# A transformer-like chain on one core: x hats made by TensorE and ScalarE, TensorE's branch turned round, one bias add moved

## The edit

The x hats of a tap are no longer read from DRAM. `sel` gets nine more blocks that copy a tap's x position (in three bfloat16 parts) to all 128 partitions; TensorE spreads it with two products of 512 columns into shared banks (`spread_x`), ScalarE takes Abs of each and one Relu over 1024 columns into the same buffer `hx` (`hats_x`). Taps 0 and 1 stand at the first two chunks, tap k+2 behind half 2k+1. SyncE's x loads and their waits go. On TensorE all 18 halves stand ahead of the flag; the arm for near offsets is now the first one, `mid0` and its sides stand in both arms, and the far arm lies between the near arm and the first attention. On VectorE both halves of the values' bias are added behind the first maximum.

```diff
@@ HX_AT, shared_banks @@
-LAST_HALVES = 10
+HX_AT = placed(0, [0, 1] + [UNITS + 4 * k + 3 for k in range(TAPS - 2)], G_HOOKS)
+            for k in HX_AT[n]:
+                take(p, [("hx", k, 0), ("hx", k, 1)])
@@ sync @@
-                for q in range(4):
-                    sp.dma_start(hx[k % 2][HW * q:HW * (q + 1), PAD:PAD + N],
-                                 hats[HW * (TAPS + k):HW * (TAPS + k + 1), PAD:PAD + N]).then_inc(sem(f"hx_in{k % 2}"), 16)
...
-                if not later(at(m, 1, 0)):
-                    sp.wait_ge(sem("prob_zero"), 1)
-                else:
-                    sp.wait_ge(sem("prob_T"), at(m, 32, 0))
-                for k in range(2):
-                    load_hx(m, k)
...
-                if n % 2 and k + 2 < TAPS:
-                    sp.wait_ge(sem("hat_ready"), at(m, HALVES, n + 1))
-                    load_hx(m, k + 2)
@@ tensor @@
+            def spread_x(m, n):
+                for k in HX_AT[n]:
+                    for h in range(2):
+                        bank = SHARED[image(m), "hx", k, h]
+                        claim(bank)
+                        pe.matmul(psum[bank], sel[:, (HATS + k) * P:(HATS + k + 1) * P], offs[:, h * 512:(h + 1) * 512],
+                                  start=True, stop=True).then_inc(sem("x_spread"), 1)
...
                 for u in range(UNITS):
                     if u == 0:
                         pe.wait_ge(sem("gn0_xn"), at(m, 1, 1))
+                        pe.wait_ge(sem("offs_split"), at(m, 3, 3))
+                    spread_x(m, u)
                     chunk(m, u)
...
                         chunk(m, UNITS * (k // 3 + 1) + n % 6)
+                    spread_x(m, UNITS + 2 * n + 1)
                     side(UNITS + 2 * n + 1)
-                for n in range(LAST_HALVES):
+                for n in range(HALVES):
                     sampled_half(n)
                 pe.wait_ge(sem("far_known"), at(m, 1, 1))
                 flag = pe.value_load(isfar[0:1, 0:1], min_val=0, max_val=1)
-                with pe.If(flag > 0):
-                    for n in range(LAST_HALVES, HALVES):
-                        sampled_half(n)
+                with pe.If(flag < 1):
+                    pe.drain().then_inc(sem("far_used"), len(FAR))
+                    pe.drain().then_inc(sem("far_z_ready"), UNITS)
+                    projections()
                     after_arms = dict(uses)
+                with pe.Else():
+                    uses.update(before_arms)
                     for u, (k, c) in enumerate(FAR):
...
                         far_sample(k, c).then_inc(sem("far_used"), 1)
-                with pe.Else():
-                    uses.update(before_arms)
-                    for n in range(LAST_HALVES, HALVES):
-                        sampled_half(n)
+                    projections()
                     assert uses == after_arms
-                    pe.drain().then_inc(sem("far_used"), len(FAR))
-                    pe.drain().then_inc(sem("far_z_ready"), UNITS)
...
+                def projections():
+                    for step in range(MID0_STEPS):
+                        mid0(m, step)
+                        g_side(CONV_HOOKS + step)
@@ scalar @@
+            def hats_x(m, n):
+                for k in HX_AT[n]:
+                    to = hx[k % 2][:, PAD:PAD + N]
+                    if k >= 2:
+                        act.wait_ge(sem("hat_ready"), at(m, HALVES, 2 * k - 2))
+                    elif later(at(m, 1, 0)):
+                        act.wait_ge(sem("prob_T"), at(m, 32, 0))
...
+                    for h in range(2):
+                        bank = SHARED[image(m), "hx", k, h]
+                        act.wait_ge(sem("x_spread"), at(m, 2 * TAPS, 2 * k + h + 1))
+                        released(act.activation(to[:, 512 * h:512 * h + 512], psum[bank], ACT.Abs, bias=const("xneg")), bank)
+                    act.drain()
+                    act.activation(to, to, ACT.Relu, bias=1.0, scale=-1.0).then_inc(sem("hx_made"), 1)
             def sampling(m, side):
                 for u in range(UNITS):
+                    hats_x(m, u)
                     keep_chunk(m, u)
...
                         keep_chunk(m, UNITS * (n // 6 + 1) + n % 6)
+                    hats_x(m, UNITS + 2 * n + 1)
                     side(UNITS + 2 * n + 1)
@@ vector @@
-                        dve.wait_ge(sem(f"hx_in{k % 2}"), 64 * at(m, TAPS // 2 + 1 - k % 2, k // 2 + 1))
+                        dve.wait_ge(sem("hx_made"), at(m, TAPS, k + 1))
...
-                    if a == 0 and j < 2:
-                        bank = SHARED[image(m), "v1", j]
-                        dve.wait_ge(sem("v1"), at(m, 2, j + 1))
-                        released(dve.tensor_tensor(vt[:, 4 * j:4 * j + 4, :], tiled(bank), over_tiles(const("bv1"), 4), ALU.add), bank)
-                        dve.drain().then_inc(sem("v1_kept"), 1)
+                    if a == 0 and j == 0:
+                        for h in range(2):
+                            bank = SHARED[image(m), "v1", h]
+                            dve.wait_ge(sem("v1"), at(m, 2, h + 1))
+                            released(dve.tensor_tensor(vt[:, 4 * h:4 * h + 4, :], tiled(bank), over_tiles(const("bv1"), 4), ALU.add), bank)
+                            dve.drain().then_inc(sem("v1_kept"), 1)
```

More of the change, by code:

```diff
@@ L327, in build @@
         start_cols = ecols["ident"][0]
-        sel = sb("sel_sb", [96, HATS * P], BF16)
+        sel = sb("sel_sb", [96, (HATS + TAPS) * P], BF16)
         count = sb("count_sb", [P, 2 * P], BF16)
@@ L593, in load_image @@
                 sp.dma_start(ximg, x[image(m)].rearrange("c h w -> c (h w)")).then_inc(sem("x_loaded"), 16)
-            def load_hx(m, k):
-                for q in range(4):
-                    sp.dma_start(hx[k % 2][HW * q:HW * (q + 1), PAD:PAD + N],
-                                 hats[HW * (TAPS + k):HW * (TAPS + k + 1), PAD:PAD + N]).then_inc(sem(f"hx_in{k % 2}"), 16)
             def load_hy(m, n):
@@ L622, in next_hats @@
             def next_hats(m, n):
-                k = n // 2
-                if n % 2 and k + 2 < TAPS:
-                    sp.wait_ge(sem("hat_ready"), at(m, HALVES, n + 1))
-                    load_hx(m, k + 2)
                 if n + SLOTS < HALVES:
@@ L940, in chunk, with sampling @@
                 last.then_inc(sem("z_ready"), 1)
-            def sampling(m, side):
+            def sampling(m, side, projections):
                 opened = set()
@@ L1288, in period @@
                 side = g_sides(m, p, rear, layer3, gating, nothing, nothing, experts)
+                g_side = side
+                def projections():
+                    for step in range(MID0_STEPS):
+                        mid0(m, step)
+                        g_side(CONV_HOOKS + step)
                 if front:
-                    sampling(m, side)
+                    sampling(m, side, projections)
                 else:
-                    for n in range(CONV_HOOKS):
+                    for n in range(G_HOOKS):
                         side(n)
[L1294 to L1297, removed]
                 side = x_sides(m, p, layer3, gating, nothing, nothing, experts, nothing, nothing, start, tail)
@@ L1366, in keep_chunk @@
                 act.drain().then_inc(sem("z_kept"), 1)
+            def hats_x(m, n):
[5 more added lines that the diff above has]
+                        act.wait_ge(sem("prob_T"), at(m, 32, 0))
+                    else:
+                        act.wait_ge(sem("xs_zero"), 64)
+                        act.wait_ge(sem("hats_zero"), 16 * HATS)
+                    for h in range(2):
[4 more added lines that the diff above has]
+                    act.activation(to, to, ACT.Relu, bias=1.0, scale=-1.0).then_inc(sem("hx_made"), 1)
             def sampling(m, side):
                 for u in range(UNITS):
+                    hats_x(m, u)
                     keep_chunk(m, u)
@@ L2196 @@
     early, late = layout()
-    sel = np.zeros((96, HATS, P), ml_dtypes.bfloat16)
+    sel = np.zeros((96, HATS + TAPS, P), ml_dtypes.bfloat16)
+    for k in range(TAPS):
+        for q in range(3):
+            sel[32 * q + 2 * k + 1, HATS + k, :] = 1
     for n in range(NOFF):
```

## What the kernel has to compute

```python
x = x + deform_conv2d(group_norm(x))          # 3x3, offsets from a conv of its input
x = x + Wo(attention(group_norm(x)) + group_norm(x))   # 1024 x 1024 over pixels
t = tokens(x)
t = t + attention2(layer_norm(t))             # with a fixed log bias
t = t + top2_of_8_experts(layer_norm(t))
t = t + linear_attention(layer_norm(t))       # "layer 3"
t = t + top2_of_8_experts(layer_norm(t))
x = image(t)
```

## Where the time went without the edit

| what | us |
|---|---|
| median of three runs | 2285.36 |
| the profiled execution's own time | 2275.91 |
| its span | 2274.1 |
| TensorE busy | 1854.9 (82%) |
| VectorE busy | 1491.0 (66%) |
| ScalarE busy | 1039.0 (46%) |
| DMA issues of x hats (`prob<-hats`) | 288 of 128 KB |
| DMA issues of y hats (`dist<-hats`) | 576 of 128 KB |

### One profiled run, no edit

One profiled execution on the slowest core, in us unless ns is written; L12 is line 12 of the kernel. 1 busy time (PEld: TensorE's weight loads), 2 busy tenths in 40 slices (PEclk: granted clock), 3 DMA queues, 4 the chain that ended last, 5 costly groups with the idle time before them and its releaser, 6 DMA issues.

```text
span 2274.1 us, 36010 instructions
## 1 busy us (share of the span) xinstructions
PE 1854.9 (82%) x11024; PEld 1478.1 (65%) x11024; DVE 1491.0 (66%) x3473; ACT 1039.0 (46%) x1789; POOL 571.8 (25%) x535
## 2 busy tenths in 40 slices
PE   4778869796988879897888879897898878959749
PEld 1565748575867667675766667675766657746636
DVE  2357645777667866777667876677667865685463
ACT  3134226532755245832746245841746336624323
POOL 0000030314232413243231513243231423233030
PEclk8889989998999989998999989998999979979969
DMA  7910874176465845577455846588455846531500
GB/s 256 205 38 33 179 182 120 65 167 174 134 184 159 197 133 166 179 178 200 126 171 155 197 146 178 159 187 211 118 174 155 194 132 182 147 104 64 152 28 10
DMA packets 259913, 337.53 MB, mean 148 GB/s; under 512 B 29552, under 2 KB 191840, under 8 KB 259424
## 3 DMA queue, kind: packets, MB, share of 16 engines
q1 hardware_dynamic: 243648, 297.70, 49.2%
q0 software_dynamic: 14336, 29.39, 4.6%
q10 hardware_dynamic: 1696, 7.66, 0.9%
HBM read 267.56 MB, written 67.08 MB: 147 GB/s over the span
## 4 chain that ended last, share of the span: by engine, by line
PE 32%; issue 20%; DVE 17%; ACT 7%; DMA 6%; SPq 6%; POOL 5%; DVEq 4%; ACTq 2%; POOLq 0%
PE pair L951 5%; POOL gotten L811 4%; PE pair L1088 3%; DMA dist<-hats 3%; PE pair L1258 2%; PE pair L1248 2%; PE pair L938 2%; PE pair L1138 2%; DVE dist L1683 2%; ACT L1461 2%; SPq L603 2%; PE pair L1150 2%; ACT L1433 2%; PE pair L898 1%; ACT hidden_sb L1461 1%
## 5 line engine op out<-in xcount | busy, mean ns | idle before, releaser
L951 PE MATMUL pair<-dist,thirds 128*128 128x256 f32 (+6 forms) x1440 | 297.2, 358 | 86.4 <-issue 52.1
L951 PEld LDWEIGHTS pair<-dist,thirds 128*128 128x128 f32 x1440 | 258.3, 204 | 135.3 <-issue 74.2
L1088 PE MATMUL pair<-vt,dist 128*128 128x128 f32 x2048 | 264.8, 285 | 34.6 <-DVEq L1786 28.8
L1088 PEld LDWEIGHTS pair<-vt,dist 128*128 128x128 f32 x2048 | 250.4, 199 | 56.6 <-DVEq L1786 44.2
L811 POOL DMA_INDIRECT gotten<-ys,row x224 | 240.4, 1073 | 122.8 <-issue 65.8
L1461 ACT ACTIVATE hidden_sb<-pair,wring 128x128 f32<-128x128 f32 x644 | 184.8, 368 | 161.3 <-PE pair L1138 158.2
L1683 DVE TENSOR_TENSOR dist<-dist,prob 128x1024 f32<-128x1024 f32 x144 | 173.7, 1223 | 99.6 <-DMA prob<-hats 53.6
L1138 PE MATMUL pair<-turned_sb,wring 128*128 128x128 f32 x1288 | 190.6, 293 | 54.6 <-issue 22.7
L1138 PEld LDWEIGHTS pair<-turned_sb,wring 128*128 128x128 f32 x1288 | 170.8, 203 | 91.8 <-issue 36.2
L1792 DVE TENSOR_REDUCE nmax<-pair 128x1 f32<-128x1024 f32 x128 | 156.7, 1224 | 65.8 <-PE pair L1098 55.0
L799 POOL DMA_INDIRECT xs<-tnB,row x112 | 109.1, 974 | 325.5 <-DVEq L1973 293.0
(11 more groups left out here) (257 smaller groups left out, 3106.4 us busy)
## 6 DMA issues: line engine op xcount, KB each, us to landing
dist<-hats SPq DMA_DIRECT2D x576, 128.0 KB
wring<-wa SPq DMA_DIRECT2D x161, 321.0 KB, 3.6
wring<-wb SPq DMA_DIRECT2D x161, 321.0 KB, 3.8
prob<-hats SPq DMA_DIRECT2D x288, 128.0 KB, 3.6
hats<-dist SPq DMA_DIRECT2D x40, 512.0 KB, 3.8
ys<-by SPq DMA_DIRECT2D x70, 256.0 KB, 2.7
blocks_sb<-xs SPq DMA_DIRECT2D x28, 512.0 KB, 5.6
blocks_sb<-xs SPq DMA_DIRECT2D x14, 448.0 KB, 7.6
```

What stands on the lines that cost most here:

```text
L951: last = pe.matmul(pair[0][:, a:b], z[k // 3 % 2][:, c, k % 3, :], rhs(a, b), start=bank not in opened, stop=final, skip_group_check=True)
L1088: last = pe.matmul(psum[bank][:, 0:P], prT[j % 2][:, t, :], vt[:, t, :], start=(t == 0), stop=(t == NT - 1))
```

## Timing with the edit

The kernel now needs 1.5% less time.

The changed kernel takes 2248.39 us (median of four runs, 2246.55 to 2250.65); the kernel before took 2283.86 beside it (four runs, 2278.25 to 2286.89). The ratio is 0.9848, 95% interval 0.9825 to 0.9871: 35.5 us faster, where 20.7 were forecast (2265 us), and between the forecast and its first rival (2242), nearer to the rival. A second set of five runs (experiment 5) gave 2243.94 and 0.9849 (0.9828 to 0.9869).

The account below looks back on a forecast made before the run. Transfers were taken to bound the first two images' stages, with TensorE and VectorE alternating in later ones; -10 - 7.5 - 3 + 11.5 + 3 + 8 - 22.7 = -20.7 on 2285.36 gave 2265 us, range 2241 to 2293.

Parts of the forecast that it names:

- first rival: Whole kernel: the branch costs nothing and steady stages don't grow, leaving -43 us, 2242; chance 0.20.
- the flag: Value load and compare now behind the last half, ahead of the group norm's product: +3 us, bounds 0 and +11.
- all seven chains: First image's per-tap spread, Abs, Relu and multiply: all open for 1.9 each was to give the bound -3.
- First image: Sampling stage: x-hat transfers go, TensorE becomes the bound, 56.7 in place of 65; -10 us, bounds -14 and -3.
- the jump: Jump over the far arm, ahead of the first energies: 1 us an image, +8 us, bounds 0 and +49.
- a sign against these terms: At L1683, VectorE waiting for ScalarE's hats by more than 1 us a tap would make the stage terms wrong.
- Second image: Sampling stage: 57.5 of 67, -9.5, with 2 taken back by the late start; -7.5 us, bounds -16 and 0.
- Third image: x waits and part of the branch's pause go, spreads and start come: -3 us, bounds -6 and +2.
- Fourth to eighth image: x hats already hidden, so additions at start and spreads show: +2.3 each, +11.5 us, bounds -12 and +20.
- My division of the old pause: TensorE's 6.15 us at the old branch: about 3.1 for reading the flag, about 3 for the fetch.
- second rival: Ahead of the energies nothing covers the pause: from 3.6 us an image slower; 2293 at 4.5, 2306 at 6.15; chance 0.18.
- The bias: Both values' bias adds behind the first maximum free the bank before L1138: -22.7 us, bounds -22.7 and 0.

Follow-up runs that it names:

- experiment 5: The changed kernel once more, without an edit: 2243.94 us against 2280.94 for the kernel before, ratio 0.9849.
- experiment 9: Changed kernel with TensorE's branch in its old place and unread transfers (832 of 1024 columns) where the x hats' were: 2251.02 us, ratio 0.9881.
- experiment 6: Changed kernel with TensorE's branch back ahead of half 10, far arm first; hats and bias add as changed: 2233.00 us, ratio 0.9802.
- experiments 4: The kernel before once more, without an edit, for a second profile: 2273.21 us in its profiled run.
- experiment 8: Changed kernel without flag, branch and far arm on TensorE: 2232.07 us, ratio 0.9794.
- experiments 1 and 11: Kernel before with only the values' bias add moved: 2250.59 us, ratio 0.9857; changed kernel with the old bias adds: 2269.28 us, ratio 0.9962.

## Review

### Why the prediction was right, and where its terms were wrong

The direction, the list of terms and the place of the new pause were right. The total was short by 15 us, the sum of six sizes. By the runs the terms come to -17, -8, +3, 0, 0, +11 and -26, in all -37 against the 35.5 measured. Of the first rival, the steady stages and the flag came true, the free jump did not.

Some of the working does not follow from its own numbers. With all seven chains open for 1.9 the first image's bound is about 0, not -3; with the 2.5 real in five images, theirs is about -1, not -12; and the fifth image's waits for x hats add up to 1.1, not under 0.8. No row shows the 0.3 of drain in each of ScalarE's makes; in the changed kernel a make takes 2.41 (1469.25 to 1471.66 in the seventh image), not 2.7.

**First image: -10 forecast, -17 without the jump.** The chain of reasons held (transfers go, TensorE bounds), the floor was wrong. I took TensorE's busy time of 50.54 for a floor; it had been measured at a granted clock of 0.85. The same ten products of the first half, kernel before and changed kernel:

```profile
62.27 3.70 PE L951 MATMUL pair<-dist,thirds 128*128 128x224 f32 x10 [7.42 <-DVE dist L1683]
```

```profile
60.06 1.87 PE L947 MATMUL pair<-dist,thirds 128*128 128x224 f32 x10
```

Before, TensorE had idled 7.42 and ran them at the lower of its two levels (granted 0.50 over these 3.70 us); without the waits the whole stage is granted 1.00, and with seven pairs of spreads more the busy time is 45.97. In experiment 9 the waits return, and with them 0.91 and 50.77. The chains that I feared open cost about 2 in all. VectorE did wait 16.5 for ScalarE's hats there, in five waits over nine taps, more than the 1 a tap that I had named as a sign against these terms; with TensorE busy for nearly the whole stage the waits cost little, so the sign was badly chosen. I had also looked for stages of 57 to 60.

**Second image: -7.5 forecast, -8 without the jump**, by luck. The stage gave 13.2, the start took 2.7, and behind the stage a wait for GpSimd's step of the group norm took another 2.4:

```profile
298.24 0.16 DVE L1634 SCALAR_TENSOR_TENSOR nmrF<-gstF,rstdF 128x1 f32<-128x1 f32 x1 [3.18 <-POOL rstdF L760]
```

Before it was 0.74, and 0.74 again in experiment 9; the shorter stage met GpSimd's side work at another place. From the group norm's first product to the energies it is 10.6 before, 13.1 in experiment 6 and 10.8 in experiment 9, whose stage is longer.

**Third image: -3 forecast, about +3.** Its stage lasts 68.1 to 70.4 in the nine kernels with hats on the chip and 69.2 with the branch alone, against 66.1 to 66.6 in the three others. TensorE's busy time rose by 4 at a granted clock of 0.93 instead of 0.97; why it is lower there was not tried.

**Fourth to eighth image: +11.5 forecast, 0 measured.** From first chunk to the stage's end these five take 409.1 before and 409.5 changed (406.9 and 408.0 in experiments 4 and 5). The start got 0.5 longer, not 1.9: 0.9 of it came out of a wait for VectorE between the second and third chunk (1.50 before, 0.59 changed). The spreads, 1.6 of busy time in the seventh image, came out of TensorE's waits, whose sum in that stage fell from 10.6 to 8.8.

**The flag: +3 forecast, 0.** The wait before L844 is 2.03 to 2.07 in five images (2.03 and 2.04 before), and 3.7 to 5.5 in the three where a pause at VectorE's own branch shows, as before. My division of the old pause into 3.1 for reading and 3 for the fetch was right in its second part and wrong in its first. A TensorE instruction packet of 16 KB marks each of these branches. Narrow windows of the DMA queues find it in the seventh image of the kernel before (1546.3 to 1546.4), of hats alone (1524.0 to 1524.1) and of experiment 9 (1527.3 to 1527.5), and at the jump of the changed kernel's second image (306.9 to 307.0):

```profile
q8 instruction: 1, 0.02, 83.6%
q8 instruction: 1, 0.02, 86.2%
q8 instruction: 1, 0.02, 41.4%
q8 instruction: 1, 0.02, 71.5%
```

Where only the branch holds the next product, the product starts 2.5 to 3.1 us after the packet, in every kernel with a branch (3.5 to 4.0 in three places, each with another such packet just ahead); without a branch (experiment 8) no packet stands in the 5 us ahead of the energies. What went with the traffic lies ahead of the packet. Before, it starts 1.9 to 4.2 behind the end of TensorE's products (1543.07 in the seventh image); in the six plain pauses of experiment 9 it starts 1.1 to 1.5 behind it, and with hats alone 0 to 1.2 ahead of it. So most of the 3.1 was a wait that the transfers caused; whether they held up the reading of the flag or the request for the packet is not shown.

**The jump: +8 forecast, 14.0 seen and 11 paid.** The seventh image after the change, with the earlier trace rows to compare:

```profile
1566.86 0.60 PE L885 MATMUL pair<-early_sb,tnB 128*128 128x128 f32 x4
1567.68 1.63 DVE L1737 SCALAR_TENSOR_TENSOR q<-pair,early_sb,q 64x512 fp32r<-64x512 f32 x2
1570.06 1.19 PE L1095 MATMUL pair<-k,q 128*128 128x512 f32 x2 [2.59 <-DVEq L1741]
```

The energies start 2.38 behind VectorE's q, before 0.96. The profile names VectorE, the last wait by its clock; that VectorE was not the one is seen in the kernels without a jump there, 0.8 to 1.3 in all images but four (1.6 to 2.1, with TensorE still at queued products). In the second image, where the queued products end early, the full length is bare:

```profile
304.93 1.95 PE L878 MATMUL pair<-early_sb,xrows 128*128 128x128 f32 x16
309.70 0.71 PE L1095 MATMUL pair<-k,q 128*128 128x512 f32 x2 [2.83 <-issue]
```

The packet starts with the last queued product's end (306.88), and the DMA engines are busy 0.04 of the pause: these 2.83 pass without traffic. Ahead of it they are full (1.12 over 4 us). In the seventh image (0.84 over 4 us) the packet starts 0.1 ahead of the products' end; in the six others (0.02 to 0.59) it starts 0.9 to 1.9 ahead, and 1.1 to 1.8 are left to see.

The second rival's mechanism is thus real, at 1.4 to 1.8 us an image where 3.6 were needed to turn the sign. What I had not seen is that the change's first part had already taken the pause away: with hats on the chip the old place costs little (experiment 6 against 8: 0.9 by the medians, 5 by the first two stages), so the turned branch gave up 11 us for it.

The Trainium skill, "Runtime: NRT & Kernel Launch", section "Instruction fetch mechanics", says that a taken branch outside the fetched window waits for a transfer of its target. Every run with a branch agrees, by the packets above. How long it waits, the runs show: 2.5 to 3.1 us from the packet to the next product, as well with the DMA engines idle (0.04 in the pause above) as with them full (1.09 in the pause of the earlier trace rows). With what lies ahead of the packet the whole pause was 4.5 to 7.7 where they were full, and 3.9 to 4.5 in six images with 81% of the bytes put back.

**The bias: -22.7 forecast, -27 to -38 alone and some -26 beside the others.** The bank was the cause (experiments 1 and 11). Where the excess comes from stays open: in the profile of the bias add alone the five stretches are 21 shorter, and VectorE's waits for energies ahead of a maximum fall by 25, from 55.0 to 30.1; the plain runs gained 27 or more.

### What to carry to other kernels

A part's worth depends on the others: measure a change's parts alone and together, the branch gained 0.28% alone and cost 0.47% beside the hats, whose missing transfers had already freed its fetch. A busy time read at a low granted clock is no floor: take TensorE's work at the duration it has where it is not made to wait. Ahead of a jump leave TensorE queued work and no drain, and place it where the DMA queues are not full.

### What the runs showed of the hardware that I had not expected

A taken jump on TensorE took 2.5 to 3.1 us from its instruction packet to the next product (3.5 to 4.0 in three places), with the DMA engines idle or full; how much of that shows depends on the work queued ahead of the jump. The load on the DMA engines moved the packet: transfers that no engine computes with (experiment 9) brought a pause that was at most 2.6 back to 3.9 to 4.5. And a drain in front of a jump costs: 4.2 to 5.0 us of idle time with drains, 2.3 to 3.9 with increments, in the five images that have no pause at VectorE's branch, while the same drains without a jump (experiment 8) left 2.03 or 2.04.
